# A selective-scan tower: x is scaled by VectorE from an inverse root kept in PSUM, and GpSimd's sums and products take another order

## The edit

`weigh_x` leaves ScalarE and `scale_x` leaves GpSimd. ScalarE writes the inverse root back into the PSUM bank that held the mean square, and VectorE makes the weighted and scaled x of it in slot 18 with two operations, one for each half of the width. TensorE's first turn of the u\*dt products, which uses that bank, now waits for the scaled x. GpSimd's six pieces of dt work stand in slots 16 to 21 as sum, sum, product, sum, product, product; VectorE's `take_ndt`, TensorE's `turn_dtu` and ScalarE's `keep_dtu` are moved to fit.

```diff
             def inverse_rms(fi):
                 act.wait_ge(ln_ready, fi.count(1, 1))
-                act.wait_ge(ww_in, fi.layers(16))
-                act.activation(rs, rs, ACT.Exp, scale=-0.5).then_inc(rs_ready, 1)
-
-            def weigh_x(fi):
-
-                for k in range(KT):
-                    ins = act.activation(xn[:, k, :], x_all[:, k, fi.tokens()], ACT.Copy, scale=nw_v[:, k:k + 1])
-                ins.then_inc(xr_ready, 1)
+                act.activation(NORM_BANK[0:KP, :], rs, ACT.Exp, scale=-0.5).then_inc(rs_ready, 1)
...
-            def scale_x(fi):                                     (GpSimd)
-
-                pool.wait_ge(rs_ready, fi.count(1, 1))
-                pool.wait_ge(xr_ready, fi.count(1, 1))
-                pool.tensor_tensor(xn, xn, rs.unsqueeze(1).to_broadcast([KP, KT, CH]), ALU.mult
-                                   ).then_inc(xn_ready, 1)
...
                     times_c(g, j)
                     if j in (2, 4, 6) and not first:
                         gate_z(b, j // 2 - 1)
-                    if front and j in (16, 17, 18):
-                        add_ln(f, j - 16)
-                    if front and j in (19, 20, 21):
-                        take_dtu(f, j - 19)
-                    if norm and j == 22:
-                        scale_x(h)
+                    if front:
+                        if j in (16, 17, 19):
+                            add_ln(f, (16, 17, 19).index(j))
+                        if j in (18, 20, 21):
+                            take_dtu(f, (18, 20, 21).index(j))
...
-                    if norm and j == 18:                         (ScalarE)
-                        weigh_x(h)
                     if front and 19 <= j < 23:
                         spread_diag(f, j - 19)
-                    if front and j in (22, 23):
-                        keep_dtu(f, j - 22)
+                    if front and j in (21, 23):
+                        keep_dtu(f, (j - 21) // 2)
...
+            def scale_x(fi):                                     (VectorE)
+
+                dve.wait_ge(ww_in, fi.layers(16))
+                dve.wait_ge(rs_ready, fi.count(1, 1))
+                for k in range(KT):
+                    ins = dve.scalar_tensor_tensor(out=xn[:, k, :], in0=x_all[:, k, fi.tokens()], scalar=nw_v[:, k:k + 1],
+                                                   in1=NORM_BANK[0:KP, :], op0=ALU.mult, op1=ALU.mult)
+                ins.then_inc(xn_ready, 1)
...
-                        if j in (18, 19, 20):
-                            take_ndt(f, j - 18)
+                        if j in (17, 18):
+                            take_ndt(f, j - 17)
+                        if j == 20:
+                            take_ndt(f, 2)
...
+                    if norm and j == 18:
+                        scale_x(g.plus(2))
...
                 if m == 0 and norm:                              (TensorE, turn_dtu)
-                    pe.wait_ge(ln_ready, fi.count(1, 2))
+                    pe.wait_ge(xn_ready, fi.count(1, 2))
...
-                    if front and j >= 21:
-                        turn_dtu(f, j - 21, norm)
+                    if front and j in (20, 22, 23):
+                        turn_dtu(f, (20, 22, 23).index(j), norm)
```

More of the change, by code:

```diff
@@ L182, in lm_tower @@
         rs_ready = sem("rs_ready")
-        xr_ready = sem("xr_ready")
         xn_ready = sem("xn_ready")
@@ L523, in _ @@
                                         ).then_inc(tok_rows[g], 16)
-            def scale_x(fi):
-                pool.wait_ge(rs_ready, fi.count(1, 1))
-                pool.wait_ge(xr_ready, fi.count(1, 1))
-                pool.tensor_tensor(xn, xn, rs.unsqueeze(1).to_broadcast([KP, KT, CH]), ALU.mult
-                                   ).then_inc(xn_ready, 1)
             def times_c(g, j):
@@ L572, in step @@
                         gate_z(b, j // 2 - 1)
-                    if front and j in (16, 17, 18):
-                        add_ln(f, j - 16)
-                    if front and j in (19, 20, 21):
-                        take_dtu(f, j - 19)
-                    if norm and j == 22:
-                        scale_x(h)
-            scale_x(Step(0, 0))
+                    if front:
[3 more added lines that the diff above has]
+                            take_dtu(f, (18, 20, 21).index(j))
             for m in range(IB):
@@ L584, in _ @@
                 take_dtu(Step(0, 0), m)
-            scale_x(Step(0, 1))
             steps_loop(pool, step)
@@ L775, in step @@
                         inverse_rms(h)
-                    if norm and j == 18:
-                        weigh_x(h)
                     if front and 19 <= j < 23:
                         spread_diag(f, j - 19)
-                    if front and j in (22, 23):
-                        keep_dtu(f, j - 22)
+                    if front and j in (21, 23):
+                        keep_dtu(f, (j - 21) // 2)
             p = Step(0, 0)
@@ L787, in _ @@
             inverse_rms(p)
-            weigh_x(p)
             for m in range(IB):
@@ L802, in _ @@
             inverse_rms(p.plus(1))
-            weigh_x(p.plus(1))
             take_a(p)
@@ L918, in _, with scale_x @@
                 layer_norm(e, x0_g[g % 2], 2 * g + 1).then_inc(x0_ready, 1)
+            def scale_x(fi):
+                dve.wait_ge(ww_in, fi.layers(16))
[4 more added lines that the diff above has]
+                ins.then_inc(xn_ready, 1)
             def tap(fi, m, k):
@@ L1031, in _ @@
             p = Step(0, 0)
+            scale_x(p)
             for m in range(IB):
@@ L1038, in _ @@
             less(p)
+            scale_x(p.plus(1))
             for m in range(IB):
@@ L1208, in in_proj @@
                     need(pe, dtut_ready, fi.count(IB, 0))
-                    pe.wait_ge(ln_ready, fi.count(1, 1))
                 elif m == 2:
```

## What the kernel has to compute

```python
def rmsnorm(x, w):
    return x * lax.rsqrt(jnp.mean(x * x, axis=-1, keepdims=True) + EPS) * w

def mamba_layer(x, p):
    in_w, cw, cb, xp_w, dtw, dtb, a_log, dp, ow, nw = p
    h = rmsnorm(x, nw)
    xz = jnp.einsum('blh,ch->blc', h, in_w)
    u, z = jnp.split(xz, 2, axis=-1)
    u = jax.nn.silu(causal_conv(u, cw, cb))
    proj = jnp.einsum('bli,ci->blc', u, xp_w)
    dt_r, Bm, Cm = (proj[..., :R], proj[..., R:R + N], proj[..., R + N:])
    dt = jax.nn.softplus(jnp.einsum('blr,ir->bli', dt_r, dtw) + dtb)
    A = -jnp.exp(a_log)
    y = selective_scan(u, dt, A, Bm, Cm, dp)   # h = exp(dt*A)*h + dt*u*B;  y = sum(h*C) + u*D
    y = y * jax.nn.silu(z)
    return x + jnp.einsum('bli,hi->blh', y, ow)
```

## Where the time went without the edit

| | before |
|---|---|
| median of three runs | 12817.39 us |
| profiled execution, its time | 12812.37 us |
| profiled execution, its span | 12810.4 us |
| TensorE matmul busy | 11177.2 us (87%) |
| VectorE busy | 10340.8 us (81%) |
| ScalarE busy | 9758.6 us (76%) |
| GpSimd busy | 9562.7 us (75%) |

### One profiled run, no edit

The page is one execution under the profiler, slowest core; times in us unless marked ns, Lnnn a source line. Parts: engine busy times, 40 slices in busy tenths (PEclk is TensorE's granted clock), DMA queues, the critical chain, the costliest instruction groups (busy, mean ns, idle before and its releaser), DMA issues.

```text
span 12810.4 us, 204354 instructions
## 1 busy us (share of the span) xinstructions
PE 11177.2 (87%) x64152; PEld 6811.9 (53%) x64240; DVE 10340.8 (81%) x8535; ACT 9758.6 (76%) x20515; POOL 9562.7 (75%) x4813
## 2 busy tenths in 40 slices
PE   4999999999999999999999999999999999766657
PEld 2555555555555555555555555555555555422212
DVE  6888888888888888888888888888888888666666
ACT  5887888788878887888888887888788878555545
POOL 5888888888888888888888888888888888500000
PEclk7999999999999999999999999999999999878878
DMA  2111111111111111111111111111111111100000
GB/s 61 54 53 46 57 55 53 45 57 55 53 45 54 58 51 49 52 57 51 50 52 57 55 48 50 57 55 48 50 54 58 48 50 54 40 12 12 13 13 11
DMA packets 591676, 605.75 MB, mean 47 GB/s; under 512 B 47729, under 2 KB 580898, under 8 KB 590242
## 3 DMA queue, kind: packets, MB, share of 16 engines
q1 hardware_dynamic: 587554, 585.62, 14.2%
q0 software_dynamic: 3072, 6.30, 0.2%
HBM read 568.73 MB, written 10.49 MB: 45 GB/s over the span
## 4 chain that ended last, share of the span: by engine, by line
POOL 38%; issue 22%; PE 22%; DVE 13%; ACT 3%; POOLq 1%; DVEq 0%; DMA 0%; SPq 0%; ACTq 0%; another core or an unknown queue 0%
POOL state L538 30%; DVE state L965 5%; PE b_bank L1275 5%; PE y_bank L1288 4%; POOL exp_t L563 3%; POOL xn_rs L529 2%; POOL dt_w L552 2%; PE y_bank L1407 2%; DVE u_buf L928 1%; PE c_bank L1320 1%; POOL gated L545 1%; PE k_bank L1228 1%; PE f_bank L1220 1%; DVE u_buf L936 1%; ACT d_b L872 1%
## 5 line engine op out<-in xcount | busy, mean ns | idle before, releaser
L538 POOL TENSOR_TENSOR state<-state,c_bc 128x1024 f32<-128x1024 f32 x3072 | 7639.7, 2490 | 1410.3 <-DVE state L965 1393.9
L965 DVE TENSOR_TENSOR_SCAN state<-decay,b_bank 128x1024 f32<-128x1024 f32 x3072 | 6990.4, 2279 | 1709.4 <-PE b_bank L1275 1658.4
L706 ACT ACTIVATE decay<-dt_w,ea 128x508 f32<-128x508 f32 x6144 | 4025.3, 708 | 230.2 <-DVE state L965 194.7
L1275 PE MATMUL b_bank<-d_b,dtu_t 64*128 64x256 f32 x24576 | 3562.8, 409 | 385.7 <-DVE state L965 159.5
L1288 PEld LDWEIGHTS y_bank<-ident,state 128*128 128x128 f32 x24576 | 2840.4, 143 | 1254.7 <-issue 1123.5
L1288 PE MATMUL y_bank<-ident,state 128*128 128x128 f32 x24576 | 3317.3, 279 | 8.9 <-POOL state L538 7.9
L1275 PEld LDWEIGHTS b_bank<-d_b,dtu_t 64*128 64x128 f32 x24576 | 2165.2, 190 | 1089.0 <-issue 668.3
L719 ACT ACTIVATE d_b<-id,bt 128x64 f32<-128x64 f32 x8192 | 2054.8, 335 | 0.0
L1220 PE MATMUL f_bank<-xn_rs,win 96*128 96x512 f32 x1536 | 894.8, 711 | 142.8 <-POOL xn_rs L529 138.6
L1320 PE MATMUL c_bank<-gated,wbk 128*96 128x512 f32 x1536 | 722.5, 606 | 3.1 <-POOL gated L545 2.2
L647 ACT ACTIVATE exp_t<-u_buf 128x512 f32<-128x512 f32 x384 | 239.3, 623 | 637.2 <-DVE u_buf L928 637.2
(11 more groups left out here) (224 smaller groups left out, 11286.1 us busy)
## 6 DMA issues: line engine op xcount, KB each, us to landing
c_bc<-c_scratch SPq DMA_DIRECT2D x1024, 512.0 KB, 3.6
win<-in_w_in_dram SPq DMA_DIRECT2D x16, 576.8 KB, 4.3
c_scratch<-bct SPq DMA_DIRECT2D x512, 8.0 KB, 1.5
wbk<-in_w_back_dram SPq DMA_DIRECT2D x16, 288.0 KB, 4.2
xn_rs<-dt_w SPq DMA_DIRECT2D x32, 128.0 KB, 2.2
xn_rs<-state SPq DMA_DIRECT2D x32, 128.0 KB, 2.3
xn_rs<-win SPq DMA_DIRECT2D x32, 128.0 KB, 2.3
h_scratch<-c_bc SPq DMA_DIRECT2D x4, 768.0 KB, 3.4
```

Of the source, the lines that this page charges most:

```text
L538: pool.tensor_tensor(s_j, s_j, c_bc[:, QN * q:QN * q + QN, 2 * S * pr:2 * S * (pr + 1)].rearrange("p n (b t) -> p b n t", b=2), ALU.mult). ...
L706: act.activation(decay[:, grp % 3, :, n, 1:S], nd[:, :, 1:S], ACT.Exp, scale=ea[:, a:a + 1]).then_inc(decay_full, 1)
L965: dve.tensor_tensor_scan(state[:, j % RS, :, :, :].rearrange("p a n t -> p (a n t)"), decay[:, j // 2 % 3, 2 * pr:2 * pr + 2, :, :].rearra ...
L1275: ins = pe.matmul(out_v, dtu_t[rows, i, 2 * pr + h, :], d_b[rows, pr, h, QN * q:QN * q + QN, :], start=True, stop=True)
```

## Timing with the edit

The kernel now needs 1.7% more time.

The kernel got slower: 13026.02 us (median of four runs, 13011.29 to 13033.0) against 12815.71 us for the kernel before (four runs), a ratio of 1.0167 with a 95% interval of 1.0147 to 1.0188. The profiled execution has a span of 13029.6 us.

A forecast was written before the change was run, and what follows sets the result against it. The prediction saw TensorE stopping at turns between steps for the scaled x. It took 139 us for that wait and perhaps 10 for earlier turning off 12817: 12668, say 12670 us, range 12560 to 12780.

The forecast's parts named there:

- TensorE's wait for the scaled x goes: At the turn between steps, the next first in_proj stops waiting for GpSimd's scaled x: 66 x 2.1 = 139 us off.
- The new order of the dt work is worth little: In the dt work, the first u*dt product can be turned a slot earlier: perhaps 10 us more off.
- The 1.5 us a step of scaling on VectorE are absorbed: In slot 18 VectorE gains two operations, about 1.5 us a step; scan 19 slips, but almost all of it is absorbed.
- Only every second turn, the one with TensorE's wait for the scaled x, gains: At the turns between steps: 66 turns with the wait gain 2.1 us each; the other turns count for nothing.
- The strongest way to the other side: VectorE's 1.5 us in dense slots delays scans and GpSimd's sums: 192 us against 139 saved, about 12870 us; slower 0.09.

## Looking back

### Why the prediction was wrong

The main cause of the 210 us: the new order of the dt work makes two of VectorE's three -dt operations (`take_ndt`) start right behind a GpSimd instruction that holds them up, and with the scaling on VectorE as well, the slack that would have hidden this is used up. Each of the two has both operands in SBUF and took 2.84 and 2.73 us in place of 0.66, and VectorE also waited 1.29 and 0.37 us for the dt sums that release them. With only these two operations moved one scan later, the changed kernel took 12560.15 us in place of 13026.02, which is 253 us less than the kernel before. With one operand of one of them taken from PSUM, its place kept, that operation took 0.69 us and the kernel 12786.23 us. The order alone does not make the loss: with x still scaled by GpSimd, it cost 43 us (12855.78 against 12812.92).

- *TensorE's wait for the scaled x goes: right.* Idle time before the first in_proj's matmuls fell from 142.8 to 8.1 us. With the scaling moved and the old order kept, the kernel took 12716.96 us against 12812.92, 96 us off where 139 were counted for it.
- *The new order of the dt work is worth little (10 us, for the earlier turning): this is the step that failed.* I priced the order only by when GpSimd's products and TensorE's turns would come. I left out VectorE's -dt operations, of which the order places two directly behind the sums that they wait for, and so put their wait and their longer run at nothing. Between scan 16 and scan 23 a step took 27.99 us in place of 21.92; of these 6.07 us, waiting for sums made 1.66, longer -dt operations 3.34 and the scaling about 1.3.
- *The 1.5 us a step of scaling on VectorE are absorbed: in part right alone, wrong together.* The two operations took 1.39 us. The turn, from scan 23 to the next step's first convolution tap, had slack: in the kernel before VectorE was idle for 8.42 of its 17.47 us. The turn fell to 14.43 us with the scaling alone, to 12.89 with the order alone, to 13.20 with both. What the order had already used, the scaling could not use again. The new order alone cost 43 us, the scaling alone gained 96, both together cost 210. With the new order in place, the scaling on VectorE cost 13026.02 - 12855.78 = 170 us, or 1.3 us a step: nearly its whole duration.
- *Only every second turn, the one with TensorE's wait for the scaled x, gains: borne out in the main.* With the scaling alone, the section from scan 16 to scan 23 grew by 2.29 us in every step (the scaling, and -dt operations of 3.90 us in place of 2.92). The turns with that wait fell from 16.44 to 11.35 us, 2.80 us more than is needed to make up for it; the others fell from 18.50 to 17.52, so a step with such a turn took 1.31 us longer. I had counted 2.1 us off for the first kind and nothing for the second; the 96 us are what is left of both.
- *The strongest way to the other side* named VectorE's dense slots, scans that slip and GpSimd behind them, and about 12870 us. The place was right: GpSimd's waiting for scans rose from 1393.9 to 1893.9 us. But it spoke of the scaling's 1.5 us alone, when the order brought about 5 us more to the same slots.

The Trainium skill, in "SBUF — State Buffer", section "Who interferes with whom", says that a VectorE instruction with two SBUF inputs contends with a GpSimd instruction that reads SBUF, that the port pair which they share is an exclusive lock, that issue order decides who blocks, and that a VectorE instruction with at most one SBUF input, outside the 2-port modes, does not contend. The traces here agree: the -dt operation took 2.84 us behind GpSimd's start, 0.69 us when 0.03 us ahead of it (GpSimd then took 2.88 in place of 2.35), and 0.69 us with one operand in PSUM.

What stays open: what sets the turn's length near 13 us once the slack is gone was not tried. Nor was it taken apart why the kernel with the two -dt operations moved is 157 us faster than the one with the scaling alone (12560.15 against 12716.96).

### What to carry to other kernels

A VectorE operation with two SBUF operands that waits for a GpSimd result is released just as GpSimd starts its next instruction, if that one is ready (here 0.06 and 0.17 us after its start), so it pays for the rest of that one as well (2.84 and 2.73 us in place of 0.66). Put a VectorE operation that runs without GpSimd between, here a scan, or give it an operand in PSUM; both were tried here, and both helped. When work is reordered on one engine, price the operations of the others that the order releases, and not only its own. Two changes that each fit into the same slack need not fit together: add up section by section before adding gains.

### What the runs showed of the hardware that was not expected

After many of its stops TensorE's work itself ran slower. In one step of the changed kernel it waited for the late scan and then took 2.08 us for eight matmuls that take 1.13 elsewhere (timeline of that step; then the granted clock of the stretches before and during it):

```profile
5665.27 4.45 DVE L952 TENSOR_TENSOR_SCAN state<-decay,b_bank 128x1024 f32<-128x1024 f32 x2
...
5667.59 2.08 PE L1267 MATMUL b_bank<-d_b,dtu_t 64*128 64x256 f32 x8 [3.14 <-DVE state L952]
```

```profile
core 0: us, PE busy (x), PEclk, DMA share, GB/s
5664.00:5667.50 3.50, 0.45 (x5) 0.98 0.48 165
5667.60:5669.60 2.00, 2.00 (x8) 0.50 0.08 19
```

The granted clock was 0.50 in that stretch, the lower of its two levels (1.2 GHz), after 3.14 us of idle time. The kernel before has the same pair, 3.10 us of idle time and then 2.08. It was not so after every stop: between 1,000 and 10,500 us of the changed kernel TensorE stood idle for more than 2.5 us ahead of these matmuls 177 times, and the eight of them then took over 1.6 us in 100 cases; in the kernel before it was 49 of 54. So a delayed scan can slow the work of the engine that waited for it. Between scan 16 and scan 23 this cost VectorE almost nothing: its idle time there grew from 1.20 to 2.50 us a step, and 1.66 us of waiting for dt sums, less a wait of 0.41 us for a decay that is gone, make 1.25 of these 1.30. What it costs at the turn was not measured.
